# Moving the probability and the guard for non-finite values from the last combine into the limited experts

**Trace summary.** The page is one execution under the profiler, slowest core; times in us unless marked ns, Lnnn a source line. Parts: engine busy times, 40 slices in busy tenths (PEclk is TensorE's granted clock), DMA queues, the critical chain, the costliest instruction groups (busy, mean ns, idle before and its releaser), DMA issues. The chain is left out here.

```text
span 2117.0 us, 44986 instructions
## 1 busy us (share of the span) xinstructions
PE 1675.4 (79%) x16564; PEld 879.9 (42%) x16565; DVE 1075.4 (51%) x2167; ACT 741.8 (35%) x1729; POOL 451.1 (21%) x459
## 2 busy tenths in 40 slices
PE   4799999999999999961899983755888985088843
PEld 2144443434343434330666652632555655044422
DVE  3237474656566564542443335605988928211128
ACT  2022222222231313121343333432877839133323
POOL 0000202020201111112455551200000005534432
PEclk9899999999999999985999995888999996599975
DMA  4836262626262626331222215313011111122213
GB/s 138 302 79 172 63 156 63 151 62 152 62 156 58 157 64 145 78 130 40 64 70 76 69 50 167 87 37 69 23 24 43 24 26 38 41 79 68 71 45 134
DMA packets 115212, 186.91 MB, mean 88 GB/s; under 512 B 21752, under 2 KB 86284, under 8 KB 111970
## 3 DMA queue, kind: packets, MB, share of 16 engines
q1 hardware_dynamic: 97888, 139.60, 26.1%
q0 software_dynamic: 15696, 43.50, 6.1%
q10 hardware_dynamic: 1458, 1.40, 0.2%
HBM read 74.22 MB, written 55.93 MB: 61 GB/s over the span
## 5 line engine op out<-in xcount | busy, mean ns | idle before, releaser
L769 PE MATMUL attention_ps_a<-moe_big,attention_tap 120*32 120x512 f32 x4096 | 452.9, 598 | 17.4 <-DMA moe_big<-attention_pad 17.4
L769 PEld LDWEIGHTS attention_ps_a<-moe_big,attention_tap 120*32 120x32 f32 x4096 | 143.7, 109 | 315.7 <-issue 292.9
L324 POOL DMA_INDIRECT rows<-attention_r_xt,attention_r_slot x128 | 124.7, 974 | 449.1 <-DVE attention_r_slot L288 272.2
L505 DVE TENSOR_SCALAR attention_att<-attention_ps_a,attention_consts 128x512 f32<-128x512 f32 x128 | 103.5, 809 | 199.6 <-PE attention_ps_a L769 196.7
L528 DVE RECIPROCAL attention_rs<-attention_sq 128x512 f32<-128x512 f32 x48 | 160.7, 3349 | 43.3 <-ACT attention_sq L676 42.5
L1456 POOL DMA_INDIRECT results<-gated_y,gated_dest x144 | 139.9, 971 | 153.7 <-ACT gated_y L1397 99.9
L2034 PE MATMUL sample_ps_s<-sample_spread,sample_dist 64*32 64x64 f32 (+1 forms) x6144 | 121.1, 248 | 43.1 <-DVE sample_spread L1941 23.5
L1985 ACT ACTIVATE sample_spread<-sample_dist,sample_own 128x1024 f32<-128x1024 f32 x128 | 140.3, 1155 | 40.2 <-DVE sample_dist L1929 40.1
L1334 PE MATMUL gated_ps_x<-moe_big,gated_xT 128*128 x296 | 142.8, 606 | 8.9 <-issue 5.8
L2034 PEld LDWEIGHTS sample_ps_s<-sample_spread,sample_dist 64*32 64x32 f32 (+1 forms) x6144 | 105.1, 109 | 90.9 <-issue 90.6
L1425 DVE TENSOR_TENSOR gated_hid<-gated_gate,gated_ps_x 128x256 f32<-128x256 f32 x148 | 59.4, 419 | 152.7 <-ACT gated_gate L1392 146.1
(11 more groups left out here) (260 smaller groups left out, 2662.8 us busy)
## 6 DMA issues: line engine op xcount, KB each, us to landing
moe_big<-attention_pad SPq DMA_DIRECT2D x640, 114.8 KB
rows<-in_zeros POOLq DMA_DIRECT2D x12, 1225.5 KB, 13.0
gated_xin<-rows SPq DMA_DIRECT2D x38, 258.0 KB, 2.7
k_yin<-results SPq DMA_DIRECT2D x16, 512.0 KB, 4.5
sample_image<-xrows SPq DMA_DIRECT2D x32, 256.0 KB, 4.6
moe_big<-in_moe_w SPq DMA_DIRECT2D x3, 2048.0 KB
limited_xin_e<-rows SPq DMA_DIRECT2D x9, 645.0 KB, 4.5
X<-in_x SPq DMA_DIRECT2D x8, 512.0 KB, 11.6
```

The costliest lines, as they stand in the source:

```text
L324: pool.indirect_dma_start(self.rows, bass.IndirectOffsetOnAxis(ap=self.slot[:, b % 2, j, t:t + 1], axis=0), self.xt[:, b % 2, t, :], None, ...
L505: dve.tensor_scalar(att[:, slot_of(odd, s), hg, j * HALF:(j + 1) * HALF], cv[j][:, :], bias[:, s, hg:hg + 1], floor[:, hg:hg + 1], ALU.add ...
L769: last = pe.matmul(rows16(cv[j][SLOT * h:SLOT * (h + 1), :]), taps[s - 1][:, 4 * hg + h, dy, :], src[:, :, 0:W], start=(dy == 0), stop=(dy ...
```

**Old kernel.**

- time, median of 3 runs: 2118.44 us (2113.5 to 2119.49)
- profiled execution: 2118.85 us, span 2117.0 us, mean granted TensorE clock 0.902
- TensorE / its weight loads busy: 1675.4 us (79%) / 879.9 us (42%)
- VectorE / ScalarE / GpSimd busy: 1075.4 us (51%) / 741.8 us (35%) / 451.1 us (21%)
- HBM read / written: 74.22 MB / 55.93 MB

**Reference program.**

```python
def _L1_ffn_ref(h, gate_w, gate_b, w1, b1, w2, b2):        # h normalised
    x = h.reshape(T, D)                                    # T 8192, D 128, E 8, F 512
    probs = jax.nn.softmax(x @ gate_w + gate_b, axis=-1)
    idx = jnp.argmax(probs, axis=-1)
    prb = jnp.take_along_axis(probs, idx[:, None], axis=1)[:, 0]
    one_hot = jax.nn.one_hot(idx, E)
    pos = (jnp.cumsum(one_hot, axis=0) * one_hot).sum(-1).astype(jnp.int32) - 1
    kept = pos < C                                         # C 1280 places for each expert
    buf = jnp.zeros((E, C, D)).at[idx, jnp.where(kept, pos, C)].set(x, mode='drop')
    hmid = jax.nn.relu(jnp.einsum('ecd,edf->ecf', buf, w1) + b1[:, None, :])
    ybuf = jnp.einsum('ecf,efd->ecd', hmid, w2) + b2[:, None, :]
    y = ybuf[idx, jnp.minimum(pos, C - 1)] * (prb * kept)[:, None]
    return jnp.nan_to_num(y, nan=0.0, posinf=10000.0, neginf=-10000.0)
# then t = t + _L1_ffn_ref(...), and back to channels
```

**Change tried.**

`route` writes rows of 130 values, the last of which is the token's probability (zero where the token has no room). In `limited_experts` the second product has its operands swapped, so that tokens come out on partitions and nothing is transposed back; the bias comes as a row loaded onto all partitions. VectorE adds it, ScalarE multiplies each tile by the probability, VectorE applies the guard one part later in five operations, and then the tile is scattered. The loads of the next rows and weights wait for the guarded result in place of the transposed input or the transposes back. `combine` is replaced by `collect` in this place: load, transpose, add, store. The first layer keeps `combine`.

```diff
@@ -1158,7 +1158,7 @@
                         link(dve.tensor_tensor(picked[:, :, :], place[:, :, :], hot[:, 0, t], ALU.mult))
                         link(dve.tensor_reduce(kept[:, t], picked[:, :, :], AX.X, ALU.add))
                         link(dve.tensor_scalar(kept[:, t], kept[:, t], float(slots_of), None, ALU.is_lt))
-                        link(dve.tensor_tensor(weights[:, t, 0], weights[:, t, 0], kept[:, t], ALU.mult))
+                        link(dve.tensor_tensor(xt[:, t, C + 1], weights[:, t, 0], kept[:, t], ALU.mult))
                         link(dve.tensor_tensor(place[:, :, :], place[:, :, :], per_tile(shift[:, 0]), ALU.add))
                     for j in range(top):
                         link(dve.tensor_tensor(picked[:, :, :], place[:, :, :], hot[:, j, t], ALU.mult))
...
@@ -1584,6 +1584,59 @@
                         for q in range(GROUP):
                             last = pe.transpose(banks[p % 2][:, q * P:(q + 1) * P], total[:, p % 2, q, :], ident[:, :])
                         last.then_inc(T_done.sem, 1)
+
+
+def collect(nc, sems, ident, X, results, out):
+
+    mem = Memory(nc, "collect")
+    GROUP = 4
+    with mem:
+        y = mem.sb("y", [P, NT, C])
+        banks = mem.banks("ps_c", 4)
+
+        def sem(s):
+            return sems.enter_context(nc.semaphore("c_" + s))
+
+        y_in = [sem(f"y_in{k}") for k in range(4)]
+        T_done, x_ready, stored = sem("T_done"), sem("x_ready"), sem("stored")
+        src = results.rearrange("(k p) c -> p k c", p=P)
+        GROUPS_C = NT // GROUP
+        with nc.Block() as block:
+
+            def loads(eng, which):
+                for n in range(which, GROUPS_C, 2):
+                    if n >= 4:
+                        eng.wait_ge(y_in[n % 4], 16 * (n // 4))
+                    eng.dma_start(y[:, GROUP * n:GROUP * (n + 1), :], src[:, GROUP * n:GROUP * (n + 1), :]).then_inc(y_in[n % 4], 16)
+
+            @block.scalar
+            def _(act):
+                loads(act, 1)
+
+            @block.sync
+            def _(sp):
+                loads(sp, 0)
+                for b in range(B):
+                    sp.wait_ge(x_ready, 2 * (b + 1))
+                    sp.dma_start(out[b], X[:, b * N:(b + 1) * N]).then_inc(stored, 16)
+                sp.wait_ge(stored, 16 * B)
+
+            @block.tensor
+            def _(pe):
+                for n in range(GROUPS_C):
+                    pe.wait_ge(y_in[n % 4], 16 * (n // 4 + 1))
+                    if n >= 4:
+                        pe.wait_ge(x_ready, n - 3)
+                    for q in range(GROUP):
+                        last = pe.transpose(banks[n % 4][:, q * P:(q + 1) * P], y[:, GROUP * n + q, :], ident[:, :])
+                    last.then_inc(T_done, 1)
+
+            @block.vector
+            def _(dve):
+                for n in range(GROUPS_C):
+                    dve.wait_ge(T_done, n + 1)
+                    cols = X[:, n * HALF:(n + 1) * HALF]
+                    dve.tensor_tensor(cols, cols, banks[n % 4][:, :], ALU.add).then_inc(x_ready, 1)
 
 
 TAPS = 9
...
@@ -2082,14 +2135,16 @@
     NPART = 2 * len(PARTS)
     with mem:
         sb = mem.sb
-        w1, w2, bias = sb("w1_e", [P, 2, F1]), sb("w2_e", [P, 2, FC, C]), sb("bias_e", [P, 2, FC + 1])
-        xin = sb("xin_e", [P, 2, CAP_TILES, ROW])
+        w1, w2, bias = sb("w1_e", [P, 2, F1]), sb("w2_e", [P, 2, FC, C]), sb("bias_e", [P, 2, FC])
+        b2 = sb("b2_e", [P, 2, C])
+        xin = sb("xin_e", [P, 2, CAP_TILES, ROW + 1])
         xT = sb("xT_e", [P, 2, HALF])
         hid = sb("hid_e", [P, FC, HALF])
-        yT = sb("yT_e", [P, HALF])
-        y = sb("y_e", [P, 2, 4, C])
+        total, y = sb("total_e", [P, 2, 4, C]), sb("y_e", [P, 2, 4, C])
+        high, low, over = sb("high_e", [P, 4, C]), sb("low_e", [P, 4, C]), sb("over_e", [P, 4, C])
         dest = sb("dest_e", [P, 2, CAP_TILES], I32)
-        pT, h0, h1, h2, h3, pY, pB = mem.banks("ps_e", 7)
+        pT, h0, h1, h2, h3, pY0, pY1 = mem.banks("ps_e", 7)
+        pY = [pY0, pY1]
         pH = [h0, h1, h2, h3]
 
...
@@ -2099,11 +2154,11 @@
             return Sig(nc, sems, "e_" + s, per)
 
         x_in = [sig(f"x_in{k}", 16) for k in range(2)]
-        w_in = [sig(f"w_in{k}", 48) for k in range(2)]
+        w_in = [sig(f"w_in{k}", 64) for k in range(2)]
         xT_done, xT_ready = sig("xT_done", NPART), sig("xT_ready", NPART)
         h_done, h_ready = sig("h_done", NPART * FC), sig("h_ready", NPART * FC)
-        y_done, yT_ready = sig("y_done", NPART), sig("yT_ready", NPART)
-        b_done, y_ready = sig("b_done", NPART), sig("y_ready", NPART)
+        y_done, y_ready = sig("y_done", NPART), sig("y_ready", NPART)
+        total_ready, scaled_ready, guarded = sig("total_ready", NPART), sig("scaled_ready", NPART), sig("guarded", 4 * NPART)
         dest_ready, y_sent = sig("dest_ready", 2), sig("y_sent", NPART)
         out_sem = [sem(f"y_out{u}") for u in range(2)]
...
@@ -2128,19 +2183,20 @@
                 with sp.Fori(0, TURNS) as i:
                     for k in range(2):
 
-                        b_done.wait(sp, i, NP * (k + 1) - NPART)
+                        y_ready.wait(sp, i, NP * (k + 1) - NPART)
                         e = 2 * i + k
                         sp.dma_start(w1[:, k, :], d["moe1_w1"][bass.ds(e, 1)].rearrange("a p n -> p (a n)")).then_inc(w_in[k].sem, 16)
                         sp.dma_start(w2[:, k], d["moe1_w2"][bass.ds(e, 1)].rearrange("a p f c -> p (a f) c")).then_inc(w_in[k].sem, 16)
                         sp.dma_start(bias[:, k, :], d["moe1_b"][bass.ds(e, 1)].rearrange("a p n -> p (a n)")).then_inc(w_in[k].sem, 16)
-
-
-                        xT_ready.wait(sp, i, NP * k)
+                        sp.dma_start(b2[:, k, :], d["moe1_b2"][bass.ds(e, 1)].broadcast_to([P, C])).then_inc(w_in[k].sem, 16)
+
+
+                        y_ready.wait(sp, i, NP * k)
                         rows_of(2 * i + 1 + k, 1 - k)
 
             @block.tensor
             def _(pe):
-                for t in (xT_done, h_done, y_done, b_done):
+                for t in (xT_done, h_done, y_done):
                     t.prime(pe)
...
@@ -2164,36 +2220,42 @@
                             transposes(i, g + 1)
                         else:
                             transposes(i + 1, 0)
-                        yT_ready.wait(pe, i, g)
-                        for f in range(FC):
-                            h_ready.wait(pe, i, FC * g + f + 1)
-                            last = pe.matmul(pY[:, 0:n * P], w2[:, k, f, :], hid[:, f, 0:n * P], start=(f == 0), stop=(f == FC - 1))
+                        total_ready.wait(pe, i, g - 1)
+                        h_ready.wait(pe, i, FC * (g + 1))
+                        for q in range(n):
+                            for f in range(FC):
+                                last = pe.matmul(pY[g % 2][:, q * C:(q + 1) * C], hid[:, f, q * P:(q + 1) * P], w2[:, k, f, :], start=(f == 0), stop=(f == FC - 1))
                         last.then_inc(y_done.sem, 1)
-                        yT_ready.wait(pe, i, g + 1)
-                        y_ready.wait(pe, i, g)
-                        for q in range(n):
-                            last = pe.transpose(pB[:, q * P:(q + 1) * P], yT[:, q * P:(q + 1) * P], ident[:, :])
-                        last.then_inc(b_done.sem, 1)
 
             @block.scalar
             def _(act):
-                for t in (h_ready, y_ready):
-                    t.prime(act)
+                h_ready.prime(act)
+                scaled_ready.prime(act)
+
+                def scale(i, g):
+                    k, t0, n = part(g)
+                    total_ready.wait(act, i, g + 1)
+                    y_sent.wait(act, i, g - 1)
+                    for q in range(n):
+                        last = act.activation(y[:, g % 2, q, :], total[:, g % 2, q, :], ACT.Copy, scale=xin[:, k, t0 + q, C + 1:C + 2])
+                    last.then_inc(scaled_ready.sem, 1)
+
                 with act.Fori(0, TURNS) as i:
                     for g in range(NPART):
                         k, t0, n = part(g)
-                        w_in[k].wait(act, i, 48)
+                        w_in[k].wait(act, i, 64)
                         for f in range(FC):
                             h_done.wait(act, i, FC * g + f + 1)
                             y_done.wait(act, i, g)
                             act.activation(hid[:, f, 0:n * P], pH[f][:, 0:n * P], ACT.Relu, bias=bias[:, k, f:f + 1]).then_inc(h_ready.sem, 1)
-                        b_done.wait(act, i, g + 1)
-                        y_sent.wait(act, i, g - 1)
-                        act.activation(y[:, g % 2, 0:n, :], pB[:, 0:n * P].rearrange("p (q c) -> p q c", c=C), ACT.Copy).then_inc(y_ready.sem, 1)
+                        if g:
+                            scale(i, g - 1)
+                        if g == NPART - 1:
+                            scale(i, g)
 
             @block.vector
             def _(dve):
```

(37 more changed lines are left out.)

**Predicted.** VectorE was taken to bound the final combine and TensorE the experts; 2118 - 33 (last stage) - 18 (experts) + 7 (late last scatter) = 2074 us, plus 2 us for later loads, gave 2076 us, range 2062 to 2092 us.

**After the run.** Change in run time: -0.5%.

| | before | after |
|---|---|---|
| median of 6 runs | 2117.86 us | 2106.44 us (2104.62 to 2109.9) |
| span of the profiled execution | 2117.0 us | 2105.0 us, mean granted clock 0.905 |
| ratio to before | | 0.995, 95% interval 0.9936 to 0.9965 |

The change saves 11 us; the forecast was 42. These are busy times in windows of the changed kernel, with the columns of the earlier trace rows: the experts over one turn, three windows around the end of a turn, and two of the new last stage.

The account below looks back on a forecast made before the run.

Parts of the forecast that it names:

- The last stage: Final combine, VectorE-bound by guard and addition: new stage bound by transfers, estimated 31 us, 33 us less.
- The swapped product: Experts' second product on TensorE: 32 weight loads and short matmuls replace 8 long ones, staying near 3.6 us.
- The wait for all four activations: Experts: the product now waits for all four activations, giving 0.3 to 0.5 us back in each part.
- The experts: TensorE-bound experts: about 0.8 us saved in each of 24 parts, about 18 us.
- close behind: Experts: scatter, 0.97 us a tile plus a wait for each part's landing, allows little more saving.
- The end of the experts: After the experts: guard of two parts and their two successive scatter rounds add about 7 us.
- Later loads of rows and weights: Loads of rows and weights come later; 2 us taken for this.
- The other side: Experts: VectorE guard, late scatter and guard-waiting loads form one loop; each part 2.5 us longer, 2130 us; slower 0.03.

**Why the prediction was wrong.**

The main cause of the small gain, 11.4 us where 42 were forecast: the experts became slower instead of faster, because ScalarE's scaling of a part waits for a buffer which an earlier part's scatter still holds, and the ReLU activations that TensorE needs stand behind it in the same queue. The experts run in four turns of six parts. At each of the three boundaries between turns ScalarE waited 6.13 to 6.29 us so and TensorE 6.16 to 6.43 us, and the product after it took 5.42 to 6.57 us instead of 3.84 us; in the window of the shortest of these the granted clock was 0.69. With a third buffer for the scaled tiles, and nothing else changed, the kernel took 2083.8 us in place of 2106.4 us, and TensorE's waits at these places were 0.34 to 0.90 us.

Step by step:

- **The last stage, forecast 33 us shorter.** Right. It went from 63.9 to 30.2 us, where 31 us were estimated; with the new last stage put alone into the kernel before, and probability and guard left out, the kernel took 2086.4 us, 32.4 us less. The reason was right too: the guard on VectorE had bounded it, and transfers bound it now, at 83 to 85% of their engines' time.
- **The swapped product, forecast to stay near 3.6 us.** Nearly right: 32 short matmuls and weight loads take 3.84 us, 0.24 us more. The row that the forecast rested on, eight of them in 0.97 to 1.06 us, makes 3.9 to 4.2 us when taken four times, and not 3.6 us. The wait for all four activations left 0.34 and 0.56 us of TensorE's time in the parts with a four-tile product, as forecast.
- **The experts, forecast 18 us shorter.** This step failed. The saving in TensorE's own work is real, if smaller than forecast: a part of four tiles takes 8.05 us (1982.40 to 1990.45) where nothing stalls, for 8.65 us before, 0.6 us less in place of 0.8. With the third buffer the products took 167.8 us, 14.4 us less than the 182.2 us before. As made they took 191.9 us, 9.7 us more. The prediction said that the scatter, at 0.97 us a tile and one landing a part, was "close behind" TensorE and allowed little more saving; so it counted the scatter only as a rate. The rate was indeed close: with the third buffer GpSimd was at the fourth part of a turn at 1900.62, 1943.37, 1985.00 and 2026.11 us, 41.1 to 42.8 us apart, while the products kept up. What had no term was who waits for a landing: with two buffers the scaling at a turn's end, and with it the next activations, waits for the fourth part's scatter, and the first of those scatters began only behind the first part's late guard. Two more runs agree: with the guard placed ahead of the addition, the same instructions took 2088.2 us; with no guard at all, and two buffers, the kernel took 2073.4 us. The amount of the guard's work is not the cause, as the products took 166.9 us without it and 167.8 us with it and a third buffer. Not shown is what two buffers would give if the scaling of a turn's last part were put behind the next turn's first activations, as it is for every other part.
- **The end of the experts, forecast 7 us longer.** Right in kind, mis-sized: it became 10.9 us longer (16.8 for 5.9 us from the last product to the issue of the last scatter). The forecast had two rounds of scatter there; three were left, begun at 2049.41, 2056.90 and 2064.19 us, each after the landing of the one before. The third buffer did not shorten this (17.7 us), the earlier guard did (12.1 us), and so did leaving the guard out (9.4 us).
- **Later loads of rows and weights, forecast 2 us.** Not seen in the turns: TensorE's transposes never waited for rows again after the first ones. The first product began 1.7 us later than before, and waited 1.11 us for the load of the new bias row; 1.4 us of the delay were there at the first transposes already.
- **The other side, a loop of guard, late scatter and loads, at 2130 us.** The loop was named, and slower was given 3 chances in 100. Its guard and late scatter were there, but they stalled TensorE once in a turn and not in each part, and the loads took no part in it: 9.7 us lost over the experts, where 2.5 us in each of 24 parts would be 60. Its time was also summed wrongly: 2118 - 33 + 60 + 7 + 2 is 2154 us, not 2130.

Behind the issues, a buffer is held until its part has landed: of the 20 waits of GpSimd that show this in the changed kernel 13 took 2.08 to 2.28 us and seven 4.28 to 4.87 us. The Trainium skill, in DMA: Bandwidth & Descriptors, section Anatomy of one DMA — SWDGE (gpsimd) path, puts the fixed cost of a transfer issued by GpSimd at about 2.0 us, most of it the receipt of the write. The trace agrees with the sum in those 13 waits; how it divides, no run here shows.

**What to carry to other kernels.**

When work moves from a stage of its own into a pipeline that another engine bounds, its busy time is the smaller question: follow each buffer from the write that fills it to the landing of the transfer that frees it, and look at which instruction waits for that, and what stands behind it in the same in-order queue. Here a buffer was held through a guard deferred by one part and a scatter, and two buffers that had been enough before were one too few; a third gave back 22.6 us, and an earlier place for the guard 18.3 us. Deferred work also has to be drained at the end, where nothing hides it: 16.8 us here for 5.9 us before.

**What the runs showed of the hardware.**

- The issue of one tile's scatter kept GpSimd busy for 977 to 982 ns in each of 80 cases when the guard was left out, but for up to 1282 ns in the changed kernel and 1510 ns with the third buffer. These two ran beside the guard's last operation, a predicated copy on VectorE in SBUF. The Trainium skill, in GPSIMD Engine Reference, section Key points, says that GpSimd shares its SBUF interfaces with VectorE, with contention where VectorE works with two SBUF inputs or in a mode with two ports; the trace agrees in so far as only the kernels with the guard in the experts show such longer scatters. The cost was small: 82.3 us for 80 of them in place of 78.3 us.
- A landing of 2.2 us became up to 5.2 us in the changed kernel while the next rows and weights were loaded: GpSimd waited 4.49 us for the landing of the part issued up to 1963.13, with 242 GB/s moving from 1960 to 1966 us, and 2.22 us for the one before. The kernel before had such landings too, up to 4.2 us, but there ScalarE never waited for a buffer; all its waits before its copies were for TensorE.
- With the guard ahead of the addition, a stall of 2.66 us in TensorE was enough for the product after it to take 5.47 us in place of 3.84 us, at a granted clock of 0.69; with the third buffer it stayed at 3.84 us after waits of 0.34 to 0.90 us.
